# Gates carried as a 129th column of the rows, layer 1's router logits and row statistics made in the attention's tail, and the power ahead of a group's gathers

### What is the reference?

```python
def _L1_ffn_ref(x, Wr, br, ln_g, ln_b, W1, b1, W2, b2):
    xt = x.reshape(-1, x.shape[-1])
    router_probs = jax.nn.softmax(xt @ Wr + br, axis=-1)
    gates = jnp.max(router_probs, axis=-1, keepdims=True)
    idx = jnp.argmax(router_probs, axis=-1)
    onehot = jax.nn.one_hot(idx, E, dtype=xt.dtype)
    mu = jnp.mean(xt, axis=-1, keepdims=True)
    var = jnp.mean(jnp.square(xt - mu), axis=-1, keepdims=True)
    xn = (xt - mu) * jax.lax.rsqrt(var + LN_EPS) * ln_g + ln_b
    h = jax.nn.relu(jnp.einsum('te,td,edf->tf', onehot, xn, W1) + b1[idx])
    y = jnp.einsum('te,tf,efd->td', onehot, h, W2) + b2[idx]
    return (y * gates).reshape(tokens_shape + (y.shape[-1],))

x = _layernorm(x + _L1_xattn_ref(x, ctx_768, ctx_768, ...), axis=-1)
x = _layernorm(x + _L1_ffn_ref(x, ...), axis=-1)
```

### Which lines change?

X becomes the first 128 columns of a buffer of 129, and the gates are its last column: VectorE's reciprocal writes them there, the store of X carries them, a gathered block has them beside its rows, and the products, casts and reductions that made `share` are gone. The store of X now waits for the gates. In layer 1 the transposes, logits and bias move into the last steps of `L1x`, the statistics of the second norm are kept, and `x_rs`, the inverse deviation of the finished rows, is worked out from them on GpSimd; the feed-forward stage starts with the routing. `xn` is X times `x_rs`, with no shift. The cast of `batch_of` moves from GpSimd to ScalarE. In the block loop a group's power comes ahead of its four gathers, which wait for the group's variances in place of each block's statistics, and layer 1 issues the next stage's loads after the sixth group's store.

```diff
--- before.py
+++ after.py
@@ -159,7 +159,8 @@
         def sb(name, shape, dtype=F32):
             return stack.enter_context(nc.sbuf_tensor(name, shape, dtype))
 
-        self.X = sb("X", [T, B, D])
+        self.rows_of_X = sb("X", [T, B, D + 1])
+        self.X, self.gates = self.rows_of_X[:, :, 0:D], self.rows_of_X[:, :, D]
         self.ident = sb("ident", [128, 128])
         self.anti = sb("anti", [128, 128])
         self.identb = sb("identb", [128, 128], BF16)
@@ -1078,10 +1079,12 @@
     gam, bet = (given.tile(n, [T, D], row_bc(I[p + "ln_" + n])) for n in ("gamma", "beta"))
...
+    DONE_GROUPS = nb // GL
+
+    def logits_of(q):
+        return bank[:, 2 if q < DONE_GROUPS - 1 else 3, 0:B * E]
+
+    EARLY = 6
+    scaled_at = {nb: (0, range(0, 3)), nb + 1: (1, range(3, EARLY)), nb + 3: (2, range(EARLY, EARLY + 1)), nb + 7: (3, range(EARLY + 1, DONE_GROUPS))}
+    copied_at = {EARLY * GL + 10: range(3), EARLY * GL + 14: range(3, 6), EARLY * GL + 18: range(6, DONE_GROUPS)}
...
+                if n in scaled_at:
+                    k, groups = scaled_at[n]
+                    own = slice(GL * groups[0], GL * (groups[-1] + 1))
+                    x_var = core.x_var[:, own]
+                    pool.tensor_tensor(x_var, rs2[:, own], rs2[:, own], ALU.mult).then_inc(rstd_squared, 1)
+                    at(pool, rstd_squared, k)
+                    pool.tensor_tensor(x_var.unsqueeze(2), mv2[:, own, 1:2], x_var.unsqueeze(2), ALU.mult).then_inc(x_var_ready, 1)
+                    at(pool, x_var_ready, k)
+                    pool.tensor_scalar(x_var, x_var, LN_EPS, None, ALU.add).then_inc(x_var_eps, 1)
+                    at(pool, x_var_eps, k)
+                    pool.tensor_tensor(core.x_rs[:, own], x_var, core.neghalf[:, own], ALU.pow).then_inc(x_rs_ready, 1)
             for n in range(first, last_step):
                 step(n)
+            pool.wait_ge(x_rs_ready, len(scaled_at))
...
+            def turn_done(q):
+                pe.wait_ge(finished, GL * (q + 1))
+                if q >= 2:
+
+                    pe.wait_ge(done_T_ready, q - 1)
+                for b in range(GL):
+                    last = pe.transpose(done_ps[q % 2][:, b * T:(b + 1) * T], tile(X, q * GL + b), core.ident[:])
+                last.then_inc(done_turned, 1)
+
+            def route_done(q):
+                pe.wait_ge(done_T_ready, q + 1)
+                for b in range(GL):
+                    last = pe.matmul(logits_of(q)[:, (q * GL + b) * E:(q * GL + b + 1) * E], done_T[q % 2][:, b * T:(b + 1) * T], wr[:],
+                                     start=True, stop=True)
+                last.then_inc(logits_psum, 1)
...
+            turn_done(0)
+            turn_done(1)
+            for q in range(DONE_GROUPS):
+                route_done(q)
+                if q + 2 < EARLY:
+                    turn_done(q + 2)
+                elif EARLY <= q + 1 < DONE_GROUPS:
+                    turn_done(q + 1)
...
+                for q in copied_at.get(n, ()):
+                    act.wait_ge(done_turned, q + 1)
+                    if q >= 2:
+
+                        act.wait_ge(logits_psum, q - 1)
+                    act.activation(done_T[q % 2][:], done_ps[q % 2], ACT.Copy).then_inc(done_T_ready, 1)
...
-                    dve.bn_aggr(mv2[i // GL % 2][:, i % GL, :], st2[i % 2][:]).then_inc(mean_var2, 1)
+                    dve.bn_aggr(mv2[:, i, :], st2[i % 2][:]).then_inc(mean_var2, 1)
                     if i % GL == GL - 1:
                         at(dve, mean_var2, i)
                         if i >= GL:
 
                             at(dve, rstd2, i // GL - 1)
-                        dve.tensor_scalar(ve2[:].unsqueeze(2), mv2[i // GL % 2][:, :, 1:2], LN_EPS, None, ALU.add).then_inc(var_eps2, 1)
+                        dve.tensor_scalar(ve2[:].unsqueeze(2), mv2[:, i - GL + 1:i + 1, 1:2], LN_EPS, None, ALU.add).then_inc(var_eps2, 1)
             for n in range(first, last_step):
                 step(n)
+            for groups in (DONE_GROUPS - 1, DONE_GROUPS):
+                own = slice(0 if groups < DONE_GROUPS else (groups - 1) * GL, groups * GL)
+                dve.wait_ge(logits_psum, groups)
+                dve.tensor_tensor(core.router_logits[:, own, :],
+                                  logits_of(groups - 1)[:, own.start * E:own.stop * E].rearrange("t (b e) -> t b e", e=E), br[:].unsqueeze(1).to_broadcast([T, own.stop - own.start, E]),
+                                  ALU.add).then_inc(logits_ready, 1)
+            dve.wait_ge(logits_ready, 2)
...
-    XO = 0 if first else D
-    RW = XO + D
+    XN = 0 if first else D + 1
+    RW = XN + D + (1 if first else 0)
...
-            sp.dma_start(stored[:, :, XO:XO + D], X[:]).then_inc(R.rows_stored, 16)
             if not first:
-                for g in range(GROUPS):
+                for g in range(GROUPS // 2):
                     side = slice(g * GR, (g + 1) * GR)
                     sp.wait_ge(R.xn_ready, (g + 1) * GR)
-                    sp.dma_start(stored[:, side, 0:D], xn[:, side, :]).then_inc(R.rows_stored, 16)
-            core.load_following(sp)
+                    sp.dma_start(stored[:, side, XN:XN + D], xn[:, side, :]).then_inc(R.rows_stored, 16)
+            sp.wait_ge(R.prob_ready, 1)
+            sp.dma_start(stored[:, :, 0:D + 1], core.rows_of_X[:]).then_inc(R.rows_stored, 16)
+            if not first:
+                for g in range(GROUPS // 2, GROUPS):
+                    side = slice(g * GR, (g + 1) * GR)
+                    sp.wait_ge(R.xn_ready, (g + 1) * GR)
+                    sp.dma_start(stored[:, side, XN:XN + D], xn[:, side, :]).then_inc(R.rows_stored, 16)
+            if first:
+                core.load_following(sp)
             for g in range(NGROUPS):
                 k = norm_group(g)
                 sp.wait_ge(R.normed, k[-1] + 1)
                 sp.dma_start(by_block[:, k[0]:k[-1] + 1, :], z[:, k[0]:k[-1] + 1, :]).then_inc(core.rows_finished, 16)
+                if g == (BLOCKS - LEAD) // NG and not first:
+                    core.load_following(sp)
 
         @block.gpsimd
         def _(pool):
@@ -2500,18 +2563,7 @@
             pool.memset(b2_parts[:], 0.0).then_inc(R.edges_set, 1)
             given.wait(pool)
             pool.tensor_copy(lanes_b[:], lanes_of[:]).then_inc(R.tables_ready, 1)
-            pool.tensor_copy(batch_b[:], batch_of[:]).then_inc(R.tables_ready, 1)
             pool.tensor_copy(numbers_b[:], numbers[:, :, 0]).then_inc(R.tables_ready, 1)
...
-            pool.wait_ge(R.prob_ready, 1)
-            for part in range(3):
-                of = prob if part == 0 else rest
-                if part:
-                    pool.wait_ge(R.rest_ready, part)
-                pool.tensor_copy(parts[:, part, :], of[:]).then_inc(R.parts_ready, 1)
-                if part < 2:
-                    pool.wait_ge(R.parts_ready, part + 1)
-                    pool.tensor_tensor(rest[:], of[:], parts[:, part, :], ALU.subtract).then_inc(R.rest_ready, 1)
             pool.wait_ge(R.source_ready, 1)
             for k in range(LEAD):
                 gather(k)
             for g in range(NGROUPS):
+                deviations(g)
                 for k in norm_group(g):
                     if k + LEAD < BLOCKS:
-
-                        pool.wait_ge(R.stats_ready, k + 1)
                         gather(k + LEAD)
-                deviations(g)
...
-            def shares():
-                pe.wait_ge(R.marked_ready, 3)
-                for b in range(B):
-                    last = pe.matmul(sums[:, 0:3 * BLOCKS], in_lane[:, b, :], marked_p[:, b, :, :].rearrange("t a k -> t (a k)"), start=b == 0, stop=b == B - 1)
-                last.then_inc(R.share_psum, 1)
-
...
-                    act.activation(xn[:, b, :], X[:, b, :], ACT.Identity, bias=shift1[:, b:b + 1], scale=rs1[:, b:b + 1]).then_inc(R.xn_ready, 1)
-
-            for g in range(0 if first else GROUPS):
-                act.wait_ge(R.turned, g + 1)
-                if g >= 2:
-
-                    act.wait_ge(R.logits_psum, g - 1)
-                act.activation(xT[g % 2][:], tp[g % 2][:], ACT.Copy).then_inc(R.xT_by_act, 1)
-                if g >= GROUPS // 2:
-                    act.wait_ge(R.shift1_ready, 1)
-                    normed_rows(g - GROUPS // 2)
+                    act.activation(xn[:, b, :], X[:, b, :], ACT.Identity, scale=core.x_rs[:, b:b + 1]).then_inc(R.xn_ready, 1)
+
             act.wait_ge(R.exps_in, 1)
             act.activation(eq[:], eq[:], ACT.Exp).then_inc(R.exps_ready, 1)
+            given.wait(act)
+            act.activation(batch_b[:], batch_of[:], ACT.Copy).then_inc(R.tables_ready, 1)
...
-            if first:
-                split_bias()
+            split_bias()
 
             dve.wait_ge(R.exps_ready, 1)
             link(dve.tensor_reduce(sm[:], eq[:], AX.X, ALU.add))
-            dve.reciprocal(prob[:], sm[:]).then_inc(R.prob_ready, 1)
```

(62 more changed lines are left out.)

21 lines of the change are left out of this document (7 added, 14 removed).

### What did one profiled run look like?

The page is one execution under the profiler, slowest core; times in us unless marked ns, Lnnn a source line. Parts: engine busy times, 40 slices in busy tenths (PEclk is TensorE's granted clock), DMA queues, the critical chain, the costliest instruction groups (busy, mean ns, idle before and its releaser), DMA issues. The chain is left out here.

```text
span 1749.5 us, 35813 instructions; the slowest of 8 cores (1736.4 to 1749.5 us)
## 1 busy us (share of the span) xinstructions
PE 1316.9 (75%) x11964; PEld 1034.2 (59%) x11964; DVE 1172.5 (67%) x4176; ACT 869.1 (50%) x2513; POOL 798.7 (46%) x1190
## 2 busy tenths in 40 slices
PE   6978884767676784895857988658867769776878
PEld 5767773555555563892425766548846647654646
DVE  3569997999983787684993577656759444523432
ACT  3545554777772441564664688436611345222532
POOL 2789997666663752645422455426360010012000
PEclk9999996798976995998766899659968778867879
DMA  3000002330005001231023000142310300031000
GB/s 101 2 2 2 2 2 55 80 80 8 8 4 131 7 1 58 44 56 47 14 52 121 3 3 3 56 83 87 69 47 15 118 14 1 26 60 60 1 1 7
DMA packets 72565, 66.88 MB, mean 38 GB/s; under 512 B 15432, under 2 KB 65728, under 8 KB 71904
## 3 DMA queue, kind: packets, MB, share of 16 engines
q1 hardware_dynamic: 66784, 51.86, 11.5%
q0 software_dynamic: 5168, 11.87, 3.4%
q10 hardware_dynamic: 432, 0.86, 0.2%
HBM read 52.77 MB, written 11.80 MB: 37 GB/s over the span
## 5 line engine op out<-in xcount | busy, mean ns | idle before, releaser
L3869 DVE MATCH_REPLACE8 topk_W<-topk_m,topk_W 128x120 f32<-128x120 f32 x384 | 97.6, 260 | 0.0
L1770 DVE TENSOR_REDUCE L0self_mpad<-L0self_bank 128x8 f32<-128x1024 f32 x64 | 75.3, 1218 | 25.4 <-PE L0self_bank L1600 25.3
L1294 ACT ACTIVATE L1x_PT<-L1x_bank,L1x_rn 120x1024 f32<-120x1024 f32 x64 | 71.2, 1112 | 16.7 <-PE L1x_bank L1200 16.6
L1701 ACT ACTIVATE L0self_PT<-L0self_bank 128x1024 f32<-128x1024 f32 x64 | 62.0, 1021 | 34.7 <-PE L0self_bank L1613 34.7
L3863 DVE MAX8 topk_m<-topk_W 128x8 f32<-128x120 f32 x384 | 78.9, 262 | 0.0
L1600 PE MATMUL L0self_bank<-L0self_B,L0self_A 32*128 32x256 f32 x512 | 63.9, 422 | 10.4 <-ACT L0self_PT L1701 10.4
L3733 PE MATMUL topk_bank<-topk_diag,topk_P 128*120 128x128 f32 x256 | 43.1, 321 | 36.2 <-issue 28.9
L3690 POOL TENSOR_TENSOR topk_P<-topk_ex,topk_left 128x480 f32<-128x480 f32 x32 | 38.4, 1200 | 54.2 <-ACT topk_left L3793 54.1
L3733 PEld LDWEIGHTS topk_bank<-topk_diag,topk_P 128*120 128x120 f32 x256 | 36.6, 216 | 41.5 <-issue 41.4
L1600 PEld LDWEIGHTS L0self_bank<-L0self_B,L0self_A 32*128 32x128 f32 x512 | 46.7, 196 | 21.7 <-issue 17.2
L2686 ACT ACTIVATE L0ffn_hT<-L0ffn_ph,L0ffn_b1c 128x128 f32<-128x128 f32 x156 | 44.6, 369 | 28.9 <-PE L0ffn_ph L2615 28.3
(11 more groups left out here) (892 smaller groups left out, 4625.2 us busy)
## 6 DMA issues: line engine op xcount, KB each, us to landing
toeplitz<-s4d_kernel SPq DMA_DIRECT2D x8, 1024.0 KB, 8.0
L3experts_table<-in_L_experts SPq DMA_DIRECT2D x8, 514.5 KB, 11.2
soft_table<-in_L_experts SPq DMA_DIRECT2D x8, 514.0 KB, 9.2
L0ffn_W<-in_L_experts_w SPq DMA_DIRECT2D x1, 4096.0 KB
L1ffn_W<-in_L_experts_w SPq DMA_DIRECT2D x1, 4096.0 KB
L0ffn_finished<-L0ffn_z SPq DMA_DIRECT2D x9, 256.0 KB
L1ffn_finished<-L1ffn_z SPq DMA_DIRECT2D x9, 256.0 KB
L0ffn_rows<-X SPq DMA_DIRECT2D x1, 2048.0 KB, 8.2
```

What stands on the lines that cost most here:

```text
L1294: act.activation(PTs[n % 2][:, own], scores[:, own, :].rearrange("k j (c t) -> k j c t", t=T), ACT.Exp, scale=rn[n % 2][0:K, 1:2]).then_in ...
L1701: act.activation(PTs[n % 2][:, own], scores[:, own, :].rearrange("k j (c t) -> k j c t", t=T), ACT.Exp, scale=-scale).then_inc(P_ready[hal ...
L1770: dve.tensor_reduce(mpad[n % 2][:, own, 0:4], scores[:, own, :].rearrange("t j (c k) -> t j c k", k=T), AX.X, ALU.max).then_inc(max_ready, 1)
L3869: dve.match_replace(W[n % 2][:, h, :], m8[n % 2][:, q, h, :], W[n % 2][:, h, :] if q else scores[:, h, :], TAKEN).then_inc(R.taken, 1)
```

### What were the times without the change?

| | us |
|---|---|
| median of 3 runs | 1758.93 (1750.35 to 1773.93) |
| profiled execution | 1751.26 |
| its span, slowest core | 1749.5 |
| its cores | 1736.4 to 1749.5 |
| PE / DVE / ACT / POOL busy | 1316.9 / 1172.5 / 869.1 / 798.7 |
| granted clock, slowest core | 0.833 |

### Did it help?

Run time went up by 0.88%.

| | us |
|---|---|
| changed kernel, median of 20 runs | 1774.38 (1760.26 to 1817.63) |
| kernel before, median of 20 runs | 1757.85 (1742.49 to 1782.75) |
| ratio | 1.0088, 95% interval 1.0062 to 1.0115 |
| forecast | 1724, range 1709 to 1743 |

The changed kernel is 0.9% slower, some 15 us, where 29 us less was forecast. The difference is under 2% and well clear of its uncertainty.

The account below looks back on a forecast made before the run. It took layer 1's cross-attention tail and layers 0 and 1's routed stages to run serially with their neighbours; 11.7 (entry), 9.5 (layer 1 blocks) and 7.4 (layer 0) make 28.6 us off 1751.3, some 1723; predicted 1724, range 1709 to 1743.

Parts of the forecast that it names:

- Layer 1's entry: Layer 1, last normalisation to first gather: six of eight groups fit the attention's drain; net 11.7 us off.
- The term put back: Layer 1's entry: the last group's transpose, copy, product and bias, and copies ahead of the last four activations, cost 5.0 us.
- Splitting the bias inside the routing: Layer 1's routing: splitting the bias now stands inside it, 0.9 us back.
- The rows may land after the indices: 3 us back: Layer 1's entry: the store of X and gates waits for the gates and shares queues with four stores: 3 us.
- the way to lose: Rows of 129 or 258 elements: gathers pacing at 2.8 us would lose 62 us over 78 blocks, about 1785 us.
- The block loops: Routed stages' blocks: fewer weight waits, no shares, in layer 1 later loads; 9.5 us off layer 1, 7.4 off layer 0.
- 2.0 us of waits: Layer 1's blocks: the power still has sixteen gathers ahead of it, so 2.0 us of TensorE's weight waits stay.
- The multiply beside the moved cast: Layer 0: a multiply took 1.86 instead of 0.42 us beside GpSimd's cast; moving the cast to ScalarE gives 1.4.
- The sum of 28.6 us: Whole kernel: layer 1's entry 11.7, layer 1's blocks 9.5 and layer 0 7.4 us, off the profiled 1751.3.

Follow-up runs that it names:

- aligned rows: Changed kernel with layer 1's rows back at 256 elements (1024 bytes), X stored without the gates: 1747.88 us, median of 9 runs, ratio 0.9985 to the kernel before.

### Why the prediction missed

**The main cause.** The change lengthened layer 1's stored row from 1024 to 1028 bytes, so that its pieces of 516 and 512 bytes no longer begin and end at multiples of 64 bytes. On core 5 the store of 2 MB of X then took 28.7 us at about 90 GB/s in place of 9.0 us at 290, and the first gather started 23.7 us after its indices were ready, where it had started 0.5 us after them. With rows of 1024 bytes, the gate left out of them and nothing else of the change undone, X's store took 9.4 us, the first gather came 2.0 us behind the indices (both on core 0), and the kernel fell to 1747.9 us, 23 us less on cores 0 to 3 and 25 less on cores 4 to 7. With the gate kept, and every piece begun and ended at a multiple of 64 bytes (rows of 1088), it took 1747.6 us in one run. So the layout is shown as the cause of the slow store and of the loss. Without it the kernel is level with the one before (with rows of 1024 bytes the ratio was 0.9985, interval 0.9948 to 1.0022); the forecast gain does not come back with it.

**Stretch by stretch.** Means of cores 4 to 7, one profiled execution of each kernel, in us; a stretch ends where the next begins, at the first reduction of a routing, the last normalisation of a block loop, or the first VectorE instruction of the stage behind the batch-axis attention:

| stretch | before | changed | difference | forecast |
|---|---|---|---|---|
| start to layer 0's routing | 673.4 | 672.9 | -0.5 | 0 |
| layer 0, routing and blocks | 123.0 | 121.0 | -2.0 | -7.4 |
| from there to layer 1's routing | 343.9 | 331.8 | -12.1 | -15.6 |
| layer 1, routing and blocks | 121.2 | 141.6 | +20.4 | -5.6 |
| batch-axis attention, which follows | 112.9 | 121.3 | +8.4 | 0 |
| the rest | 369.1 | 370.2 | +1.1 | 0 |
| all | 1743.5 | 1758.7 | +15.3 | -28.6 |

In layer 1's stage, +24.1 us stand between the first reduction and the first add, where the slow store is, and -3.7 in the loop behind it.

**Layer 1's entry: the work moves into the attention's drain.** Right in kind, somewhat too large. The prediction moved layer 1's statistics, transposes and router products into the last steps of the attention ahead of it, and took the stretch from the last normalisation to the routing to shrink by 20.6 us less 5.0 for the last of eight groups of transposes, 15.6 in all. It shrank by 12.4 (22.7 to 10.4, both from the start of the last normalisation). Two groups stand behind the last normalisation, each a transpose, a copy that waits for it (1.88 and 2.91 us in the changed timeline) and a product: from the end of the last activation (1119.63 + 1.65 = 1121.28) to the routing's first reduction (1130.01) it is 8.7 us. The term put back should have been near 8. Splitting the bias inside the routing was put at 0.9 us; from the routing's first reduction to the indices core 5 took 20.8 us, where it had taken 19.6.

**"The rows may land after the indices: 3 us back".** This is the step that failed. The term has room for a store that starts later and shares its queues, not for one that runs slower. With aligned rows it is good (1.3 to 2.8 us); in the changed kernel the gathers stood 21 to 27 us behind their indices on cores 4 to 7, more than the entry saved. The prediction did name the longer rows (129 elements, and 258 where 257 is right) as the way to lose, but looked for the price in the gathers, at 2.8 us each and 62 us in all. The gathers did not change: 39 took 76 us on core 5 before and after. The store's rate was priced nowhere, though the diff gives its offset and its pitch.

The Trainium skill, "DMA: Bandwidth & Descriptors", Specifications, puts the bound for line rate at 512 bytes a transfer. Pieces of 512 and 516 bytes satisfy it, and the runs here show them at 90 GB/s when the pitch is 1028 bytes: the measurement decides, and the size of a piece is not enough. The same page, "How a descriptor splits into AXI transactions", says of reads that where one does not start at a 256-byte boundary, the bytes back to that boundary are fetched unused and still cost beats. Pieces of 576 bytes at a pitch of 1088 begin off such a boundary in three rows of four and still ran at 224 to 304 GB/s, so for these stores multiples of 64 bytes were enough.

**The block loops.** Right on cores 0 to 3, and not on cores 4 to 7. On core 0 TensorE waited 6.1 and 7.5 us for weights in layers 0 and 1 before, and 0.0 and 0.7 us in the kernel with aligned rows. With the old order put back into the changed kernel (the power behind the group's four gathers, the next stage's loads ahead of the loop) the waits were 6.3 and 6.9 us again, each traced to one wait of VectorE (6.9 and 7.2 us) for a power that stood behind gathers, and the loops were 7.9 and 9.4 us longer than with aligned rows. In layer 1 the prediction left 2.0 us of waits where 0.7 remained. The shares' products, casts and reductions are gone. The multiply beside the moved cast fell from 1.86 us to 0.69, not to 0.42. With aligned rows layer 0's stage was 7.8 us shorter than before on cores 0 to 3 (111.6 for 119.4), with 7.4 forecast, but 1.8 shorter on cores 4 to 7 (121.2 for 123.0). There TensorE still waited 1.2 to 5.9 us for weights in that layer (4.7 to 9.1 before). The lines behind the forecast were all read on core 1, one of cores 0 to 3.

**Why aligned rows still end 23 us above the forecast.** The sum of 28.6 us was nearly there on cores 0 to 3: with aligned rows their median fell by 21 us (1735.0 to 1713.8), with some 3 us short at the entry and some 7 us lost much later. Layer 3's cross-attention took 66.0 us on core 0 there and 59.0 before. (It took 66.0 to 66.1 us on all eight cores with aligned rows; before, 58.4 to 60.7 on five cores and 63.6 to 63.7 on three, core 1 among them.) TensorE is fully busy at the start of both, and with aligned rows it was granted less (stretch, length, busy us and instructions of PE, PEld, DVE, ACT and POOL, granted clock, DMA share, GB/s; first the kernel before, then aligned rows):

```profile
1555.00:1571.00 16.00, 15.95 (x91) 13.01 (x92) 4.53 (x10) 5.22 (x15) 0.00 (x0) 0.79 0.72 149
```

```profile
1525.00:1541.00 16.00, 16.00 (x66) 13.73 (x67) 3.81 (x8) 4.97 (x15) 0.00 (x0) 0.50 0.67 174
```

0.50 is the lower of the clock's two levels, 1.2 GHz, for the whole stretch. An earlier arrival is not the reason, since the changed kernel, which comes there later, took 66.0 to 66.1 us too on cores 4 to 7; the reason is open. Cores 4 to 7 gained only 11 us (1744.1 to 1733.1), and the metric is the slowest core, which here is one of them. There, in layer 0's loop and in the batch-axis attention, engines stand together for many microseconds and no instruction of the core releases them, as on core 6 of the changed kernel:

```profile
1315.90 2.35 DVE L2101 TENSOR_TENSOR L2self_products<-L2self_kp,L2self_q 128x1024 f32<-128x1024 f32 x2 [15.52 <-remote]
```

The kernel before has such rests too, one of 15.2 us on core 5 in layer 0, and in the run with 516-byte pieces at a pitch of 1088 it was cores 0 to 3 that ended late (1724.5 to 1759.1, against 1716.8 to 1724.4). A core's gain therefore reached the metric only in part. What these rests are is open. The later issue of the next stage's loads does not explain them: with those loads issued early again, the batch-axis attention took 109.5 to 124.9 us on cores 4 to 7, beside 118.3 to 124.1 in the changed kernel and 108.5 to 118.7 before.

**The sum.** Forecast and result are some 44 us apart: 29 less was forecast and 15 more was measured. In the table the 44 are 26 in layer 1's stage, 8 in the batch-axis attention, 5 in layer 0's stage, some 3 at the entry and near 1 in what is left. The first is the slow store, shown by the runs with aligned rows, which gave back 23 to 25. The others are read from one execution of each kernel and their causes are not shown. So the size of the loss, 15 us, owes something to rests for which the forecast had no term.

### What carries over to other kernels?

When a change adds a column to rows in DRAM, work out the byte where each piece of each store begins and ends, and price the stores as well as the gathers; one element more took a store from 290 to about 90 GB/s, and 15 further elements of padding gave nearly all of the rate back. A store whose rows are contiguous is not touched by it (layer 0's 516-byte rows, 2064 KB in 6.6 to 8.8 us), so pieces with gaps between them are what to look for. Moving the producer of indices earlier gains only until the transfer that the gathers also wait for ends last, so put its time beside the indices', and at the rate of its new layout. And read a wait on cores of both dies before its price goes into a forecast: layer 0's gain came in full on cores 0 to 3 and hardly on cores 4 to 7.

### What did the runs show of the hardware?

- Stores from SBUF to DRAM of 512- or 516-byte pieces at a pitch of 1028 bytes ran at about 90 GB/s (X in 21.2 to 35.4 us on the eight cores, with the column beside it, and 24.1 to 36.3, without). 512-byte pieces at a pitch of 1024 ran at 290 GB/s (8.9 to 9.8 us); 576-byte pieces at a pitch of 1088 at 224 to 304 (10.2 to 11.8 us for 2304 KB); 516-byte pieces at a pitch of 1088 at 115 to 140 in their slow stretch (13.3 to 19.8 us).
- The gathers from these rows are not slower: on core 0, 3.0 us to landing from rows of 1028 bytes, 3.0 and 3.1 from rows of 1024.
- One power on GpSimd queued behind gathers held VectorE for 6.9 us and TensorE for 6.3, once in a stage, with the old order (core 0, layer 0); with the power ahead of the gathers that wait is gone.
